# A four-layer graph network on one core: register reads ahead, half-row sums, 96-row loads, and a rewritten layer-1 node stage

## The chip, the cores and the metric

The kernel runs on one core of one Trainium2 chip. The metric is device time in microseconds of the whole kernel, the median of several runs.

## The reference

There are 6250 nodes with 256 features in float32, and 100000 edges that are sorted by destination. Four layers follow each other, each as `x = x + layer(relu(layernorm(x)))`. Layers 0 and 1 are the ones that matter here:

```python
support = x @ weight                                   # layer 0, 256 x 256
out = segment_sum(vals[:, None] * support[cols], rows) + bias

all_msg = einsum('nf,rfo->rno', h, weight)             # layer 1, 16 relations, each 256 x 256
all_gate = einsum('nf,rf->rn', h, gate_weight[..., 0])
msg = all_msg[rel_type, src] * norm * sigmoid(all_gate[rel_type, src])[:, None]
agg = relu(segment_sum(msg, dst))
```

In layer 0 the roles are swapped: messages are taken at the sorted index and summed at the random one, so they have to be sorted first. Layers 2 and 3 are graph attention over the same edges.

## The kernel before, in words

Nodes are laid out as 49 tiles of 128 rows; `t["x"]` and the workspace `t["agg"]` stay in SBUF through the whole program. Edges are cut into steps of at most 128 that belong to one destination tile, 8 steps (G) to a batch, 104 batches (NBAT). The program is a row of stages with a barrier of all engines between them.

**setup.** SyncE (SP) issues the loads of the five edge arrays into `raw`: 111 rows of 3584 bytes in one transfer (line 210) and the rest of 544 elements in another (L211), with chunk 0 of `x` (L204) after the first array. Then come the layer-0 weights and chunk 1 of `x`, the write of the arrays to `edge_blk` in DRAM (L218), and the other chunks of `x`. VectorE needs chunks 0 and 1 of `x` before it works out which block each step reads (L331 to L345), and GpSimd (POOL) then gathers the steps from `edge_blk` (L487). A loop over the 49 tiles normalises, transposes and multiplies, with the edge bookkeeping placed at certain tiles of it.

**sorted_edges** (layer 0's edges). The 104 batches are in 5 groups (10, 18, 26, 26, 24). For each batch TensorE makes 8 message blocks with a one-hot matrix and the tile that a register names (`messages`, L1195), ScalarE scales them (L943), and POOL scatters each of the 8 blocks to a table in DRAM that is sorted by the other index (L1260). The blocks of the group before come back four at a time, a quad: SP loads 520 KB (L905, a ring of 5), VectorE subtracts the tile's base (`localize`, L1072), ScalarE makes a one-hot matrix (L950, L953), TensorE multiplies in two pairs (`reduce`, L1205) into the two banks `p_red`, and VectorE adds the four rows of 256 to `x` at tiles that registers name (`add`, L1085). A dictionary `quad_at` spreads the quads over the batches; the last group's 60 quads (`last_quads`) come after the last batch. I call that the tail. TensorE reads the 8 tile numbers of a batch at its start (`tiles_of`, L100), VectorE the 4 of a quad in `add` (L1077):

```python
def add(q):
    _, tile = nc.values_load_multi_w_load_instructions(tile_i[0:1, g % 2, r:r + 4], ...)
    for k in range(4):
        if k % 2 == 0:
            dve.wait_ge(s["red_done"], 2 * q + (k // 2 + 1))
        freed(dve, s["added"], 4 * q + k)
        nc.vector.tensor_tensor(row, row, p_red[k // 2][:, k % 2 * F:(k % 2 + 1) * F], ALU.add).then_inc(s["added"], 1)
```

So each add waits for the one before it, and `reduce` waits until both adds of a bank are done.

**nodes(1)** (layer 1's nodes). It begins with 4 MB of weights into `agg` (L591) and the gate weights (L595); VectorE takes the statistics of all 49 tiles (L687) and six small steps (L690 to L695). A rolled loop follows, two tiles to an iteration. For a tile TensorE makes 2 transposes (L755), 2 gate products of 16 columns (L769) and 16 products of 512 columns (L775) into 4 banks; each product shows as two records. VectorE empties 4 of a tile's 8 pairs (L717) and ScalarE the other 4 (L668), and SP stores 2 MB per tile (L611).

**relation_edges** and the attention stages follow and are not touched. `relation_edges` adds its rows in halves already (L1338).

Of the kernel before, what the change touches and what calls it, by code (L numbers as in the profile page):

```python
# [12 lines left out]
F32 = mybir.dt.float32  # L13
# [7 lines left out]
P = 128  # L21
# [5 lines left out]
BP = 7  # L27
# [92 lines left out]
def setup(nc, t, ins):  # L120
# [8 lines left out]
    REST = E - FULL * BP * P  # L129
    BN = 9  # L130
# [6 lines left out]
    with ctx:  # L137
# [58 lines left out]
        with nc.Block() as block:  # L196
            @block.sync
            def _(sp):
# [8 lines left out]
                for k, a in enumerate(src_in):  # L207
                    if k >= 3:
                        a = a.bitcast(I32)
                    sp.dma_start(raw[0:FULL, k, :], a[0:FULL * BP * P].rearrange("(p j) -> p j", p=FULL)).then_inc(loaded[k], 16)  # L210
                    sp.dma_start(raw[FULL:NBP, k, 0:REST], a[FULL * BP * P:E].unsqueeze(0)).then_inc(loaded[k], 16)  # L211
                    if k == 0:
                        load_x(0)
                sp.dma_start(w[:, :, :], ins["L0_gnn_weight"].rearrange("(c p) o -> p c o", p=P)).then_inc(s["w_in"], 16)
                load_x(1)
                for j, k in enumerate(kept):
                    sp.wait_ge(loaded[k], 32)
                    sp.dma_start(blk[:, :, j, :], raw[0:NBP, k, :].rearrange("p (j e) -> p j e", e=P)).then_inc(s["blk_out"], 16)  # L218
# [79 lines left out]
            def _(dve):  # L298
# [30 lines left out]
                dve.wait_ge(loaded[0], 32)  # L329
# [22 lines left out]
                for k in (1, 2):  # L352
                    dve.wait_ge(loaded[k], 32)
# [148 lines left out]
def nodes(nc, t, ins, layer):  # L502
# [3 lines left out]
    name = f"n{layer}_"  # L506
    attention = layer == 2
    pairs = R // 2 if layer == 1 else 0
    ctx = ExitStack()
    with ctx:  # L510
        def sb(n, shape, dt=F32):
            return ctx.enter_context(nc.sbuf_tensor(name + n, shape, dt))

        sem = ctx.enter_context(semaphores(nc, name))
# [4 lines left out]
        weight = {1: "L1_gnn_weight", 2: "L2_gnn_W"}[layer]  # L519
        if layer == 1:  # L520
            w = t["agg"][:, :, :].rearrange("p t f -> p (t f)")[:, 0:2 * R * F].rearrange("p (c o) -> p c o", c=2)
        else:
            w = sb("w", [P, 2, F])
        stats = sb("stats", [P, NT, 6])
        mean, diff, var, std = (sb(n, [P, NT]) for n in ("mean", "diff", "var", "std"))
        rstd, shift = sb("rstd", [P, NT]), sb("shift", [P, NT])
        eps = sb("eps", [P, 1])
        h = sb("h", [P, 2, F])
        hT = sb("hT", [P, 2, 2, P])
        pT = [ctx.enter_context(nc.psum_tensor(name + f"pT{i}", [P, 512], F32)) for i in range(2)]  # L530
        if layer == 1:
            gate_w, gate, msg = sb("gate_w", [P, 2, R]), sb("gate", [P, 2, R]), sb("msg", [P, 2, R, F])
            pm = [ctx.enter_context(nc.psum_tensor(name + f"pm{i}", [P, 512], F32)) for i in range(4)]
            pg = [ctx.enter_context(nc.psum_tensor(name + f"pg{i}", [P, 512], F32)) for i in range(2)]
        else:
            pm = [ctx.enter_context(nc.psum_tensor(name + f"pm{i}", [P, 512], F32)) for i in range(2)]
        if attention:
            heads = 4
            bias, bias_in, biased = sb("bias", [P, F]), sem("bias_in"), sem("biased")
            att = sb("att", [P, 2, F])  # L540
            row = sb("row", [P, 2, W])
            act_h, weighed, score = sb("act_h", [P, F]), sb("weighed", [P, 2, F]), sb("score", [P, 2, H])
        weights_in, eps_set, chain, stat_done = sem("weights_in"), sem("eps_set"), sem("chain"), sem("stat_done")
        var_ready, std_ready, scale_ready = sem("var_ready"), sem("std_ready"), sem("scale_ready")
        normed, turned, copied, prod, taken, written = (both(n) for n in ("normed", "turned", "copied", "prod", "taken", "written"))
        gate_prod, scored = both("gate_prod"), both("scored")
        filled = [sem(f"filled{i}") for i in range(4)]
        emptied = [sem(f"emptied{i}") for i in range(4)]
        n_weights = {1: 2, 2: 3}[layer]

        def pipeline(eng, first, second):


            def pair(it):
                first(it, 1)
                second(it, 0)
                first(it + 1, 0)
                second(it, 1)

            first(0, 0)  # L560
            pair(0)
            with eng.Fori(1, NT // 2) as it:
                pair(it)
            second(NT // 2, 0)

        def pipeline_two(eng, first, between, second):

            def pair(it, last=False):
                first(it + 1, 0)
                between(it, 1)  # L570
                second(it, 0)
                if not last:
                    first(it + 1, 1)
                between(it + 1, 0)
                second(it, 1)

            first(0, 0)
            first(0, 1)
            between(0, 0)
            pair(0)  # L580
            with eng.Fori(1, NT // 2 - 1) as it:
                pair(it)
            pair(NT // 2 - 1, last=True)
            second(NT // 2, 0)

        with nc.Block() as block:
            @block.sync
            def _(sp):
                if layer == 1:
                    for c in range(2):  # L590
                        sp.dma_start(w[:, c, :].rearrange("p (r o) -> p r o", r=R),  # L591
                                     ins[weight][:, c * P:(c + 1) * P, :].rearrange("r p o -> p r o")).then_inc(weights_in, 16)
                    with nc.allow_non_contiguous_dma(reason="small gate weights"):
                        for c in range(2):
                            sp.dma_start(gate_w[:, c, :], ins["L1_gnn_gate_weight"][:, c * P:(c + 1) * P, 0].rearrange("r p -> p r")).then_inc(weights_in, 16)  # L595
                else:
                    sp.dma_start(w[:, :, :], ins[weight].rearrange("(c p) o -> p c o", p=P)).then_inc(weights_in, 16)
                if layer == 2:
                    a = ins["L2_gnn_att"]
                    for k in range(2):  # L600
                        sp.dma_start(att[:, k, :].rearrange("p (h d) -> p h d", h=4),
                                     a[0, :, k * 64:(k + 1) * 64].partition_broadcast(P)).then_inc(weights_in, 16)
                    sp.dma_start(bias[:, :], ins["L2_gnn_b"].partition_broadcast(P)).then_inc(bias_in, 16)

                def store(it, par):
                    i = it * 2 + par
                    if layer == 1:

                        for slot in range(4):
                            sp.wait_ge(emptied[slot], it * 4 + (2 * par + 2))  # L610
                        sp.dma_start(t["msg_table"].rearrange("(r t p) f -> t p r f", r=R, p=P)[at(i)].rearrange("a p r f -> (a p) r f"),  # L611
                                     msg[:, par, :, :]).then_inc(written[par], 16)
                    if attention:
                        sp.wait_ge(scored[par], it + 1)
                        sp.dma_start(t["head_table"].rearrange("(t p) f -> t p f", p=P)[at(i)].rearrange("a p f -> (a p) f"),
                                     row[:, par, 0:F + H]).then_inc(written[par], 16)

                store(0, 0)
                store(0, 1)
                with sp.Fori(1, NT // 2) as it:  # L620
                    store(it, 0)
                    store(it, 1)
                store(NT // 2, 0)
                sp.wait_ge(written[0], 16 * (NT // 2 + 1))
                sp.wait_ge(written[1], 16 * (NT // 2))

            if attention:
                @block.gpsimd
                def _(pool):
                    pool.wait_ge(bias_in, 16)  # L630
                    for i in range(NT):
                        pool.wait_ge(normed[i % 2], i // 2 + 1)
                        last = nc.gpsimd.tensor_tensor(t["x"][:, i, :], t["x"][:, i, :], bias[:, :], ALU.add)
                    last.then_inc(biased, 1)
                    pool.wait_ge(biased, 1)

            @block.scalar
            def _(act):
                act.wait_ge(eps_set, 1)
                act.wait_ge(var_ready, 1)  # L640
                nc.scalar.activation(std[:, :], var[:, :], ACT.Sqrt, bias=eps[:, 0:1]).then_inc(std_ready, 1)
                act.wait_ge(scale_ready, 1)

                def norm(it, par):
                    i = it * 2 + par

                    freed(act, turned[par], it)
# [32 lines left out]
            def _(dve):  # L680
# [63 lines left out]
                if attention:  # L744
                    dve.wait_ge(chain, n_links + NT * 5)
# [1589 lines left out]
```

## Time and profile before

| what | us |
|---|---|
| median of 3 runs (lowest, highest) | 5688.58 (5678.88, 5691.98) |
| the profiled execution's own time | 5684.57 |
| its span, first to last instruction | 5682.9 |
| TensorE / VectorE / ScalarE / GpSimd busy | 4072.8 / 3944.0 / 2519.4 / 3309.0 |
| matmul of the attention stages (L1989), busy | 1219.2 |
| scatters of layer 0 (L1260), busy | 808.6 |
| adds of layer 0 (L1085), busy | 451.0 |
| layer-1 node products (L775), busy | 686.6 |

No engine is busy throughout, as the stages have different limits, and a stage starts only when all engines have left the one before. So the profile is read by stage, each within its stretch of the timeline.

### The profile page before, as it was taken

To read this page: it belongs to the slowest core of one execution; us is meant where nothing else is said; L and a number is where in the kernel's file an instruction comes from. 1 tells how busy PE (TensorE), PEld (TensorE's weight loads), DVE (VectorE), ACT (ScalarE), POOL (GpSimd) and SP (SyncE) were. 2 spreads that over 40 slices of the span, in tenths; PEclk is the share of its full clock that TensorE was granted. 3 is DMA by queue.
4 is the path that set the end of the run, shared out by engine and by line. 5 is a ranking of instruction groups with operands and counts; after the bars stand their busy time and mean duration, and the time that the engine had idled before them with its cause. 6 is when DMAs were issued, how large, how long until landed. Compare 5 with 4: busy or idle time off the path is not lost. (4 is left out here: it accounts for less than half of the span.)

```text
span 5682.9 us, 77408 instructions
## 1 busy us (share of the span) xinstructions
PE 4072.8 (72%) x14423; PEld 2780.5 (49%) x14423; DVE 3944.0 (69%) x13033; ACT 2519.4 (44%) x7573; POOL 3309.0 (58%) x3523
## 2 busy tenths in 40 slices
PE   5677888897799996555655546766666577777774
PEld 3455666674444443444444434444444355555553
DVE  5566666675422224666666778888888789999998
ACT  3365667786322221000000345555554477777673
POOL 3667776770000003777777667777775477777772
PEclk9799999999999998777777778788878777777876
DMA  7899877786444444333333234444443355555553
GB/s 241 324 311 272 233 243 237 244 265 195 138 143 145 148 148 127 105 106 106 105 106 106 72 94 112 111 112 112 113 112 94 110 158 162 162 162 162 162 156 111
DMA packets 535053, 898.43 MB, mean 158 GB/s; under 512 B 73896, under 2 KB 395527, under 8 KB 529492
## 3 DMA queue, kind: packets, MB, share of 16 engines
q0 software_dynamic: 160304, 457.52, 27.4%
q1 hardware_dynamic: 374308, 436.30, 25.5%
q8 instruction: 122, 2.00, 0.1%
q14 instruction: 319, 2.61, 0.1%
HBM read 588.60 MB, written 308.81 MB: 158 GB/s over the span
## 5 line engine op out<-in xcount | busy, mean ns | idle before, releaser
L1665 POOL DMA_INDIRECT a_rows<-head_table,a_index x1664 | 1591.3, 956 | 530.4 <-issue 373.9
L1308 POOL DMA_INDIRECT e_rows<-msg_table,e_index x784 | 741.2, 945 | 1152.0 <-DMA e_index<-index_dram 913.5
L1989 PE MATMUL a_psum<-a_rows,a_S 128*128 128x272 f32 (+1 forms) x3328 | 1219.2, 527 | 69.5 <-DVE agg L1884 68.5
L1260 POOL DMA_INDIRECT sorted<-e_sent,e_index x832 | 808.6, 972 | 348.6 <-issue 193.6
L1989 PEld LDWEIGHTS a_psum<-a_rows,a_S 128*128 128x128 f32 x3328 | 824.7, 264 | 284.9 <-DVE agg L1884 114.7
L1353 PE MATMUL e_psum<-e_rows,e_S 128*128 x1664 | 586.1, 530 | 414.4 <-DVE e_S L1318 197.7
L1884 DVE TENSOR_TENSOR agg<-agg,a_psum 128x128 f32 (+2 forms) x3328 | 812.0, 284 | 76.7 <-PE a_psum L1989 59.8
L1353 PEld LDWEIGHTS e_psum<-e_rows,e_S 128*128 128x128 f32 x1664 | 450.0, 277 | 550.9 <-issue 455.5
L1085 DVE TENSOR_TENSOR x<-x,e_pred 128x256 f32 x1072 | 451.0, 421 | 348.8 <-PE e_pred L1205 195.0
L775 PE MATMUL n_pm<-agg,n_hT 128*128 128x512 f32 x1568 | 686.6, 596 | 0.0
L1205 PE MATMUL e_pred<-e_back,e_S 128*128 128x256 f32 x2144 | 564.5, 402 | 61.8 <-DVE x L1085 35.7
L1338 DVE TENSOR_TENSOR agg<-agg,e_psum 128x128 f32 x1664 | 382.2, 284 | 284.3 <-PE e_psum L1353 275.9
L1694 ACT ACTIVATE a_S<-col_no,a_stage 128x128 f32<-128x128 f32 x1664 | 508.0, 388 | 0.2
L1205 PEld LDWEIGHTS e_pred<-e_back,e_S 128*128 128x128 f32 x2144 | 410.3, 199 | 193.1 <-issue 98.9
L1195 PE MATMUL e_pmsg<-agg,e_ST 128*128 x1664 | 462.7, 414 | 39.7 <-ACT e_sent L943 39.2
L717 DVE TENSOR_TENSOR n_msg<-n_pm,n_gate 128x512 f32<-128x512 f32 x196 | 135.6, 692 | 492.2 <-PE n_pm L775 492.2
L1863 DVE TENSOR_TENSOR a_rows<-a_rows,a_bank_top 128x2048 f32<-128x2048 f32 x208 | 471.7, 2268 | 0.0
L943 ACT ACTIVATE e_sent<-e_pmsg,edges 128x256 f32<-128x256 f32 x832 | 343.0, 467 | 285.5 <-PE e_pmsg L1195 280.6
L775 PEld LDWEIGHTS n_pm<-agg,n_hT 128*128 128x128 f32 x1568 | 295.5, 191 | 351.9 <-issue 351.9
L1524 ACT ACTIVATE agg<-agg 128x1792 f32<-128x1792 f32 x6 | 10.2, 1694 | 1003.6 <-PEq L70 1003.6
L1972 PE MATMUL a_bank_join<-ident,a_join_up 1*72 1x1 f32 x208 | 35.7, 171 | 537.7 <-DVE a_join_down L1788 537.7
L1686 ACT COPY a_turned<-a_rows 128x64 f32<-128x64 f32 x208 | 62.1, 298 | 754.8 <-DMA a_rows<-head_table,a_index 754.8
(320 smaller groups left out, 5947.8 us busy)
## 6 DMA issues: line engine op xcount, KB each, us to landing
e_back<-sorted SPq DMA_DIRECT2D x268, 520.0 KB, 5.1
msg_table<-n_msg SPq DMA_DIRECT2D x49, 2048.0 KB, 7.5
a_loc_row<-loc_step SPq DMA_DIRECT2D x104, 512.0 KB
e_loc_row<-loc_half SPq DMA_DIRECT2D x104, 256.0 KB
a_rows<-head_table,a_index POOLq DMA_INDIRECT x1664
sorted<-e_back SPq DMA_DIRECT2D x24, 1040.0 KB
sorted<-zero SPq DMA_DIRECT2D x24, 1040.0 KB
sorted<-s_zeros POOLq DMA_DIRECT2D x16, 1040.0 KB
```

The source lines that it names most:

```text
L775: last = nc.tensor.matmul(pm[slot][:, :], hT[:, par, c, :], w[:, c, p * 2 * F:(p + 1) * 2 * F], start=c == 0, stop=c == 1)
L1085: nc.vector.tensor_tensor(row, row, p_red[k // 2][:, k % 2 * F:(k % 2 + 1) * F], ALU.add).then_inc(s["added"], 1)
L1195: last = nc.tensor.matmul(p_msg[i % 2][:, g % 2 * F:(g % 2 + 1) * F], ST[:, n % STR, g % 4 * P:(g % 4 + 1) * P], t["agg"][:, bass.ds(tile[ ...
L1205: last = nc.tensor.matmul(p_red[k // 2][:, k % 2 * F:(k % 2 + 1) * F], S[:, q % SR, k, :], back[:, q % BACK, k, 0:F], start=True, stop=True)
L1260: nc.gpsimd.indirect_dma_start(table(g)[:, :], bass.IndirectOffsetOnAxis(ap=index[:, b % 4, k:k + 1], axis=0), sent[:, b % 2, k, :], None) ...
L1308: nc.gpsimd.indirect_dma_start(rows[:, b % RING, :], None, t["msg_table"][:, :], bass.IndirectOffsetOnAxis(ap=index[:, b:b + 1], axis=0)). ...
L1353: last = nc.tensor.matmul(p_sum[g // 2][:, g % 2, :], S[:, b % 2, g, :], rows[:, bass.ds(slot[g], 1), :].rearrange("p a f -> p (a f)"), st ...
L1665: nc.gpsimd.indirect_dma_start(rows[:, u, g, 0:F + H], None, t["head_table"][:, :], bass.IndirectOffsetOnAxis(ap=index[:, u, g:g + 1], axi ...
L1694: last = nc.scalar.activation(S[:, u, g, :], t["col_no"][:, :], ACT.Abs, bias=stage[:, u, g, LOC:LOC + 1], scale=-1.0)
L1863: nc.vector.tensor_tensor(feats, feats, weight, ALU.mult).then_inc(s["weighed"], 1)
L1884: nc.vector.tensor_tensor(here[:, cols], here[:, cols], p_sum[g % 4][:, cols], ALU.add).then_inc(s["added"], 1)
L1989: nc.tensor.matmul(p_sum[g % 4][:, 0:WL], S[:, u, g, :], rows[:, u, g, 0:WL], start=True, stop=True).then_inc(s["sum_done"], 1)
```

## The change

It has four parts. (1) In `setup` each edge array is loaded in transfers of 96, 15 and 1 rows. (2) In `sorted_edges` the tile numbers are read earlier: VectorE reads those of quad q + 1 before it adds quad q (within a group), TensorE those of batch b + 1 after the second of a batch's four message groups. (3) Each added row of 256 is added in two halves of 128, each of which waits for the same half of the row before. (4) `nodes(1)` becomes `message_nodes`: its weights and the gate weights, laid out on every partition, are loaded in 9 transfers among the last quads; the gates are sums on VectorE over h times the gate weights; statistics come in two chunks (10 tiles, then 39 within the loop); there are 6 banks; VectorE empties 2 of 8 pairs and ScalarE 6; and all is unrolled.

```diff
@@ setup
-                    sp.dma_start(raw[0:FULL, k, :], a[0:FULL * BP * P]...).then_inc(loaded[k], 16)
+                    for lo, hi in ((0, EVEN), (EVEN, FULL)):
+                        sp.dma_start(raw[lo:hi, k, :], a[lo * BP * P:hi * BP * P]...).then_inc(loaded[k], 16)
@@ sorted_edges, SyncE
+                sp.wait_ge(s["msg_done"], NBAT * 4)
-                for q in last_quads:
+                for k, q in enumerate(last_quads):
                     load_quad(q)
+                    if k >= 8 and k % 4 == 0 and k < 8 + 9 * 4:
+                        load_message_weights(sp, nc, t, ins, k // 4 - 2)
@@ sorted_edges, VectorE
+                def read_tiles(q):
+                    if q >= NQ:
+                        return
...
+                    dve.wait_ge(s["tiles_set"], 2 * g + 2)
+                    _, tiles_read[q] = nc.values_load_multi_w_load_instructions(
...
                 def add(q):
+                    if q not in tiles_read:
+                        read_tiles(q)
+                    tile = tiles_read.pop(q)
+                    if q + 1 < NQ and quad_group[q + 1] == quad_group[q]:
+                        read_tiles(q + 1)
                     for k in range(4):
...
-                        freed(dve, s["added"], 4 * q + k)
-                        nc.vector.tensor_tensor(row, row, p_red[...], ALU.add).then_inc(s["added"], 1)
+                        for half in range(2):
+                            lo, hi = half * F // 2, (half + 1) * F // 2
+                            freed(dve, s["added"], 2 * (4 * q + k) + (half - 1))
+                            nc.vector.tensor_tensor(row[:, lo:hi], row[:, lo:hi], p_red[...], ALU.add).then_inc(s["added"], 1)
@@ sorted_edges, TensorE
-                            freed(pe, s["added"], 4 * q + k - 2)
+                            freed(pe, s["added"], 2 * (4 * q + k - 2))
...
-                    tile = tiles_of(nc, pe, t, b)
+                    tile = next_tile
...
+                        if i == 1 and b + 1 < NBAT:
+                            next_tile = tiles_of(nc, pe, t, b + 1)
@@ message_nodes, in place of nodes(layer=1)
+    PAIRS, BANKS, QUARTER = R // 2, 6, R // 4
+    CHUNKS = (slice(0, 10), slice(10, NT))
+    MORE = 6
+    BY_DVE = (2, 6)
...
+                def gates(i, q):
...
+                    nc.vector.tensor_tensor(part[:, n % 2, :, :], h[:, i % 3, :].unsqueeze(1).to_broadcast([P, QUARTER, F]),
+                                            gate_w[:, rels, :], ALU.mult).then_inc(s["multiplied"], 1)
+                    dve.wait_ge(s["multiplied"], n + 1)
+                    nc.vector.reduce_sum(total[:, i % 2, rels], part[:, n % 2, :, :], AX.X).then_inc(s["totalled"], 1)
...
+                copy(0)
+                for q in range(4):
+                    gates(0, q)
+                for i in range(NT):
+                    gates(i + 1, 0)
+                    gates(i + 1, 1)
+                    take(i, 2)
+                    for k in range(first + i * MORE, min(NT, first + (i + 1) * MORE)):
+                        bn(k)
...
+                    gates(i + 1, 2)
+                    copy(i + 1)
+                    gates(i + 1, 3)
...
+                    take(i, 6)
...
+                for i in range(NT):
+                    pe.wait_ge(s["copied"], i + 1)
+                    for p in range(PAIRS):
+                        m = i * PAIRS + p
+                        wait_emptied(pe, m - BANKS)
+                        for c in range(2):
+                            last = nc.tensor.matmul(pm[m % BANKS][:, :], hT[:, i % 2, c, :], w[:, c, p * 2 * F:(p + 1) * 2 * F], ...)
+                        last.then_inc(s["filled"], 1)
+                        if p == 4:
+                            turn(i + 1)
```

## Rows read from the trace of the kernel before

**Rows 1.** Windows: the tail and layer 1's nodes; columns in the first row.

```profile
core 0: us, PE busy (x) PEld busy (x) DVE busy (x) ACT busy (x) POOL busy (x), PEclk, DMA share, GB/s
...
1297.00:1461.00 164.00, 135.67 (x480) 83.01 (x480) 106.50 (x299) 118.96 (x299) 0.00 (x0) 0.98 0.67 189
1461.00:2200.00 739.00, 708.57 (x1862) 330.06 (x1862) 174.47 (x303) 193.74 (x492) 0.00 (x0) 0.98 0.43 145
```

**Rows 2.** Windows in setup: edge arrays in flight, then mostly `x`.

```profile
12.00:24.00 12.00, 0.63 (x2) 0.50 (x2) 4.52 (x17) 2.67 (x4) 0.00 (x0) 1.00 0.19 77
...
50.00:60.00 10.00, 8.48 (x47) 6.39 (x46) 7.67 (x23) 6.34 (x15) 2.67 (x3) 1.00 1.06 365
```

**Rows 3.** Timeline of setup: the write of the edge arrays in SyncE's queue.

```profile
25.69 14.00 SPq L218 DMA_DIRECT2D edge_blk<-s_raw  x4
```

**Rows 4.** Timeline of setup: VectorE's wait for chunk 1, POOL's first gather.

```profile
39.29 0.75 DVE L308 BATCH_NORM_STATS2 s_stats<-x 128x6 f32<-128x256 f32 x2 [18.62 <-DMA x<-in_x]
...
44.63 1.14 POOL L487 DMA_INDIRECT s_got<-edge_blk,s_block_of  x1 [40.87 <-DMA edge_blk<-s_raw]
```

**Rows 5.** Layer 0's scatters on POOL, and their waits without a releaser.

```profile
L1260 POOL DMA_INDIRECT sorted<-e_sent,e_index x832: 954/960/1435, 159.5 to 1290.1; - x167
...
  issue: 193.6, 600
```

**Rows 6.** Timeline of POOL: two of its seven long waits, 14 batches apart.

```profile
311.68 0.96 POOL L1260 DMA_INDIRECT sorted<-e_sent,e_index  x1 [7.17 <-ACT e_sent L943]
...
1231.66 0.96 POOL L1260 DMA_INDIRECT sorted<-e_sent,e_index  x1 [4.43 <-ACT e_sent L943]
```

**Rows 7.** Register reads of TensorE, and those of VectorE in `add`.

```profile
L100 PEldq TENSOR_LOAD <-tile_row x208: 587/592/2422, 153.4 to 5604.7; - x104
...
L1077 DVEq TENSOR_LOAD <-e_tile_i x268: 338/345/786, 275.5 to 1457.9; - x134
```

**Rows 8.** Timeline of the tail: VectorE's adds of a quad, then TensorE.

```profile
1386.26 0.99 DVE L1085 TENSOR_TENSOR x<-x,e_pred 128x256 f32 x2 [0.24 <-PE e_pred L1205]
1387.45 0.98 DVE L1085 TENSOR_TENSOR x<-x,e_pred 128x256 f32 x2 [0.21 <-DVE x L1085]
...
1388.74 0.99 DVE L1085 TENSOR_TENSOR x<-x,e_pred 128x256 f32 x2 [0.23 <-PE e_pred L1205]
...
1387.39 2.24 PE L1205 MATMUL e_pred<-e_back,e_S 128*128 128x256 f32 x8 [0.26 <-DVE x L1085]
```

**Rows 9.** The tail's adds, and its quad loads from issue to landing.

```profile
L1085 DVE TENSOR_TENSOR x<-x,e_pred x240: 420/421/423, 1301.4 to 1460.3; 128x256 f32 x120
...
DMA to landing us min/median/max: 3.4/3.6/4.7
```

**Rows 10.** Timeline of `relation_edges`: half-row adds (L1338).

```profile
2501.74 1.85 DVE L1338 TENSOR_TENSOR agg<-agg,e_psum 128x128 f32 x8 [0.73 <-PE e_psum L1353]
```

**Rows 11.** Timeline from the statistics to the first large product of layer 1.

```profile
1462.66 16.10 DVE L687 BATCH_NORM_STATS2 n_stats<-x  x49 [0.25 <-issue]
...
1483.53 1.03 PE L769 MATMUL n_pg<-n_gate_w,n_hT 128*128 128x16 f32 x4 [0.16 <-DVE n_hT L708]
...
1484.40 1.20 PE L775 MATMUL n_pm<-agg,n_hT 128*128 128x512 f32 x1
```

**Rows 12.** Timeline of TensorE over one tile of layer 1's nodes.

```profile
1702.02 13.98 PE L775 MATMUL n_pm<-agg,n_hT 128*128 128x512 f32 x32
...
1716.05 0.52 PE L769 MATMUL n_pg<-n_gate_w,n_hT 128*128 128x16 f32 x4
1716.42 1.96 PE L775 MATMUL n_pm<-agg,n_hT 128*128 128x512 f32 x4
```

**Rows 13.** VectorE: a product with a broadcast operand, a sum, a pair's emptying.

```profile
L1863 DVE TENSOR_TENSOR a_rows<-a_rows,a_bank_top x208: 2267/2268/2270, 3352.6 to 5614.9; 128x2048 f32<-128x2048 f32 x104
...
L394 DVE TENSOR_REDUCE s_split<-s_raw x1: 1085/1085/1085, 117.0 to 117.0; 128x7 f32<-128x896 f32 x1
...
L717 DVE TENSOR_TENSOR n_msg<-n_pm,n_gate x196: 690/692/693, 1488.1 to 2189.3; 128x512 f32<-128x512 f32 x196
```

More of the change, by code:

```diff
@@ L499, in _, with message_weights, load_message_weights, message_nodes @@
                 pool.wait_ge(t["filled"][0], 16 * FILL_FIRST)
[L502 to L508, printed above, removed]
+def message_weights(t):
+    flat_agg = t["agg"][:, :, :].rearrange("p t f -> p (t f)")
+    w = flat_agg[:, 0:2 * R * F].rearrange("p (c o) -> p c o", c=2)
+    gate_w = flat_agg[:, 2 * R * F:3 * R * F].rearrange("p (r f) -> p r f", f=F)
+    return w, gate_w
+def load_message_weights(sp, nc, t, ins, part):
+    w, gate_w = message_weights(t)
+    if part < 8:
+        c, r = part % 2, part // 2 * 4
+        sp.dma_start(w[:, c, r * F:(r + 4) * F].rearrange("p (r o) -> p r o", r=4),
+                     ins["L1_gnn_weight"][r:r + 4, c * P:(c + 1) * P, :].rearrange("r p o -> p r o")).then_inc(t["w1_in"], 16)
+    else:
+        with nc.allow_non_contiguous_dma(reason="gate weights, one column"):
+            sp.dma_start(gate_w.rearrange("p r f -> p (r f)"), ins["L1_gnn_gate_weight"].rearrange("r f a -> (r f a)").partition_broadcast(P)).then_inc(t["w1_in"], 16)
+def message_nodes(nc, t, ins):
+    PAIRS, BANKS, QUARTER = R // 2, 6, R // 4
+    CHUNKS = (slice(0, 10), slice(10, NT))
+    MORE = 6
+    BY_DVE = (2, 6)
+    BY_ACT = tuple(p for p in range(PAIRS) if p not in BY_DVE)
+    w, gate_w = message_weights(t)
     ctx = ExitStack()
@@ L531, in nodes @@
[L531 to L584, printed above, removed]
+        rstd, shift, eps = sb("rstd", [P, NT]), sb("shift", [P, NT]), sb("eps", [P, 1])
@@ L588, in _ @@
             def _(sp):
[L589 to L635, printed above, removed]
+                for i in range(NT):
+                    sp.wait_ge(s["by_act"], (i + 1) * len(BY_ACT))
+                    sp.wait_ge(s["by_dve"], (i + 1) * len(BY_DVE))
+                    sp.dma_start(table_rows[i], msg[:, i % 2, :, :]).then_inc(stored[i % 2], 16)
@@ new lines, in _ @@
+                act.wait_ge(s["eps_set"], 1)
+                deviation(0)
+                norm(0)
+                norm(1)
+                for i in range(NT):
+                    act.wait_ge(s["totalled"], 4 * (i + 1))
+                    freed(act, s["by_dve"], len(BY_DVE) * (i - 1))
+                    nc.scalar.activation(gate[:, i % 2, :], total[:, i % 2, :], ACT.Sigmoid).then_inc(s["gated"], 1)
+                    act.wait_ge(s["gated"], i + 1)
+                    for p in BY_ACT:
+                        take(i, p)
+                        if p == BY_ACT[1]:
+                            norm(i + 2)
+                        if p == BY_ACT[2] and i == (NT - CHUNKS[0].stop + MORE - 1) // MORE:
+                            deviation(1)
```

252 lines of the change are left out of this document (115 added, 137 removed).

## The prediction

> **What bounds the kernel now.** I read the windows of the stages first, then for each stage the part's own lines: timeline, sources, waits. Four places bear on the change. In setup, POOL's first gather starts at 44.63 and is released by the landing of the edge arrays' write; VectorE's wait for chunk 1 of `x` ends at 39.29 [rows 4]. While the 111-row arrays are under way the DMA engines are busy for a share of 0.19 and move 77 GB/s; at 50 to 60 us the same engines move 365 GB/s [rows 2]. So setup's first 45 us are a queue behind few engines.
>
> In the batches of `sorted_edges` POOL sets the pace: 832 scatters from 159.5 to 1290.1 [rows 5], 808.6 us busy, and after each an idle 0.30 (193.6 us over 600 waits with no releaser). 808.6 + 831 x 0.30 is 1058 of 1131 us, so at most 73 us are waits for others. Seven of these come every 14 batches, 7.17 us the first and 4.43 the last [rows 6]; as their distance is fixed by POOL's own program and not by the quads, I count them (about 30 us together, if the seven lie near these two and below) as not the change's.
>
> In the tail (60 quads, first add 1301.4, last 1460.3 [rows 9]) POOL is idle [rows 1], and TensorE and VectorE hand two banks to each other: a pair of adds takes 0.98, the next pair comes 0.21 later, and TensorE starts again 0.14 after the first pair's end (1386.26 + 0.99, then 1387.39) [rows 8]. Quad to quad is 1388.74 - 1386.26 = 2.48 us; the mean of all is 159/60 = 2.65.
>
> In layer 1's nodes TensorE is busy 708.6 of 739 us at a granted clock of 0.98 [rows 1]: 14.40 us a tile (1702.02 to 1716.42), of which the gates take 1716.42 - 1716.05 = 0.37 [rows 12].
>
> **Setup.** The five arrays (1.94 MB) and chunk 0 (0.9 MB) take 25 us and more at 77 GB/s. At 365 they take 8, so they have landed by about 12 us. Then come the write (1.6 MB), the weights and chunk 1, 2.8 MB in all. At 365 GB/s that is 8 us and the gather starts at 20; at their present pace (from the write's issue at 25.69 [rows 3] to 44.63, 19 us) it starts at 31. I take the middle, 26, as part of these 19 us was the last arrays: gain 18, ends 12 and 24. The ten further issues on SyncE are ahead of all this, a few tenths each. VectorE's 5 us from chunk 1 to the gather stay covered by the write. The 96 rows are the point: the Trainium skill (DMA: Bandwidth & Descriptors, "Why a DMA increments its semaphore by 16 and not by 1") says that the number of engines is the largest up to 16 that divides the outer size, so 3 for 111 rows, 16 for 96 and 15 for 15; 3 of 16 is 0.19, and by that rule the trace agrees. The bound at the other end is that the five later chunks of `x` queue behind this and hold the tile loop back: then 12. If the low rate is not the shape's, setup gains nothing, and the sum below is 50, 5639.
>
> **The batches.** A read of registers takes 0.592 us on TensorE and 0.345 on VectorE [rows 7]. I take it that the read holds its sequencer wherever it stands, since in the new order VectorE's still stands between `localize` and the adds: gain 0 there, at most 0.345 x 268 = 92 us of VectorE's and 62 us (0.592 x 104) of TensorE's time, of which only what reaches POOL counts. The halves do save: eight take 1.85 us [rows 10] where four whole rows take 0.99 + 0.21 + 0.98 = 2.18 [rows 8], so 0.33 a quad, and 0.5 with the gap before the next pair; over 208 quads 70 to 100 us of VectorE. POOL can take back at most 73 - 30 = 43. VectorE is only late in some stretches of groups 2 to 4, so I take half, 22, with ends 0 and 43. The Trainium skill speaks against the halves: by VectorE: DVE Perf Modes ("The TRN2 errata") each instruction pays a fixed latency, and its add formula gives 0.29 us for 128 elements and 0.42 for 256, so two halves would cost 0.16 more than a row. The 0.231 us from half to half of rows 10 says that most of it overlaps the next one; by the page alone this term is 0.
>
> **The tail.** The loop is one pair's adds plus the way through TensorE: 0.99 + 1.49 = 2.48. With halves the pair takes 0.92 (half of 1.85), so 2.42, and 2.33 if the register read no longer stands in the way (its 0.16 beside the pair's 0.21 gap). A load must land within two quads less about 1.4 us, 3.4 at 2.4 a quad, and it takes 3.4 to 4.7, median 3.6 [rows 9]: the quad loads are late next, so I keep 2.45 plus the 0.15 by which the mean now lies above 2.5, 2.6 in all: gain 3. Against it stand the 9 weight transfers in the same queue: 8 of 512 KB, 1.4 us each at 365 GB/s, and 2 MB of gate weights, 5.7 us. Traffic in the tail is 189 GB/s [rows 1], so the small ones mostly fit in the room; the big one holds its follower back by some 4 us. Net 0; ends -15 (loop at 2.33, weights hidden) and +20 (each transfer in full, 17 us, and 3 more). The wait for `msg_done` on SyncE costs nothing: the loads queued behind it also wait for the last scatters, which come later.
>
> **Layer 1's start.** Now: 49 statistics of 0.329 us from 1462.66, then 5.6 us until the first product at 1484.40, of which 0.87 gates (from 1483.53) [rows 11]. Then: 10 statistics, 3.3 us, and 5.6 - 0.87 - 0.6 (one step fewer, narrower operands) = 4.1: first product at 1470.0, 14.4 earlier. The weights have landed in the tail. But the first gates are late. A product of 2048 elements takes 2.27 us, a sum of 896 takes 1.09 [rows 13]: 0.13 or 0.15 fixed and 1.04 ns an element. A quarter (4 relations, 1024 elements) is then 1.20 + 1.22 = 2.43 with the gap between, a tile 9.7. VectorE does tile 0's gates from 1469.9 to 1479.6, then half of tile 1's (4.9), a pair (0.69), six statistics (2.0), a quarter (2.4) and the copy (0.4): tile 1 can start at 1490.0, where TensorE alone would be ready at 1470.0 + 14.0 + 1.6 (its first products are slow now, 1.20 for the first [rows 11]) = 1485.6. Loss 4.4.
>
> **Layer 1's tiles.** TensorE: 14.40 - 0.37 = 14.03. VectorE: 9.7 + 2 x 0.69 + 0.4 = 11.5, and 13.5 in the seven tiles with statistics. It hides behind TensorE, by 0.5 us only in those; if that cover goes, each of the seven costs what it is over. ScalarE: 6 pairs in place of 4, under half of a tile. Gain 48 x 0.37 = 18. Stage: 14.4 - 4.4 + 18 = 28; ends 10 (quarters 10% slower so that seven tiles stall, and 5 us of gaps) and 33.
>
> **Sum.** 18 + 22 + 0 + 28 = 68 against the profiled execution's 5684.6 us (span 5682.9): 5616.6. The median of the runs is 4.0 above that execution, so 5621.
>
> **Rivals.** (a) Everything that waits is given back: registers read ahead are free, POOL runs at its 1058 us but for its own waits, the tail at 2.33. 22 + 43 + 15 + 30 = 110, 5579. For it: VectorE's saving is larger than POOL's waits. Against: waits of POOL's suppliers also come from groups' ends and landing loads. Chance 0.13.
>
> (b) Reads ahead and halves give nothing, as a read holds its queue wherever it stands and two halves take as long as a row: batches 0, tail +10 from the weights, setup 15, nodes 25. 30 less, 5659. For it: the read stands at the same place of VectorE's queue. Against: the 0.231 us a half of rows 10. Chance 0.15. The Trainium skill's VectorE: DVE Perf Modes ("The TRN2 errata") is on this side for the halves.
>
> (c) The tile loop of setup is held by `x`, and layer 1's first tiles stall on VectorE: with (b)'s tail the sum stays under 11 us, within 0.2%. 0.2% of the time, 11 us, is about what a measurement of this kernel can tell from no change. Chance 0.06.
>
> (d) Slower: VectorE becomes the bound of layer 1's nodes. The place is `gates`, the price 49 tiles times what it is over 14.40 us. With the other terms worth 18 + 22 + 10 = 50 it decides from 15.4 us a tile, that is a quarter of (15.4 - 1.8)/4 = 3.4 us in place of 2.43. If broadcast products and sums ran at half the speed of rows 13 (4.6 us a quarter), a tile would take 20.2, 49 x 5.8 = 284 more, and the kernel 5689 + 284 - 50 = 5923. Those rows, one with a broadcast operand, are the reason that I give it 0.04.
>
> That the change does not do what it says is (b), for the reads.
>
> **How the numbers follow.** My forecast, 5621, has 0.62; its own range is 5600 to 5645 (batches 0 to 43, tail, setup and nodes at mixed ends). To hold 8 in 10 it has to take in most of (a) or (b): 5582 to 5658, which leaves out (c), (d) and the far halves of (a) and (b), 0.2 together. Faster by over 0.2%: 0.62 + 0.13 + 0.15 = 0.90; within: 0.06; slower: 0.04.
>
> **What the profile would show.** Setup: POOL's first gather near 26 and not 44.6, with over 200 GB/s from 5 to 15 us; the first scatter (159.5 now) as much earlier. Batches: first to last scatter 1109 us in place of 1131. Tail: 2.6 us a quad and 156 us, halves at 0.23, one late quad load behind the gate weights. Nodes: first product 9 to 10 us after the last add, a hole of 4 us before tile 1, then 14.0 us a tile, VectorE near 12 busy in each. Wrong would be a tile over 14.4, a quarter over 2.6 us, a gather after 35 us, or a tail above 175 us.

## The result and the profile after the change

Before: 5683.73 us, median of 4 runs (5675.76 to 5691.98). After: 5620.98 us, median of 4 (5619.72 to 5622.19). The ratio is 0.989, 95% interval 0.9879 to 0.9902: faster, by 63 us. The two profiled executions differ by the same amount (spans 5682.9 and 5619.9), so their stages can be set against each other, in us:

| stretch | before | after | gain | forecast |
|---|---|---|---|---|
| start to first scatter | 159.5 | 141.3 | 18.1 | 18 |
| first to last scatter | 1131.5 | 1103.4 | 28.2 | 22 |
| last scatter to the tail's first add | 10.4 | 10.9 | -0.5 | 0 |
| tail, first to last add | 159.3 | 166.9 | -7.6 | 0 |
| last add to layer 1's first product | 23.7 | 8.4 | 15.3 | 14.4 |
| first to last product of layer 1 | 706.0 | 688.8 | 17.3 | 13.6 |
| the rest, unchanged code | 3492.5 | 3500.2 | -7.7 | 0 |

**Setup.** Two answers of the timeline: SyncE's write of the edge arrays and POOL's first gather. Below them are two windows.

```profile
10.44 0.89 SPq L220 DMA_DIRECT2D edge_blk<-s_raw  x1
```

```profile
25.40 1.14 POOL L489 DMA_INDIRECT s_got<-edge_blk,s_block_of  x1 [21.65 <-DMA edge_blk<-s_raw]
```

```profile
core 0: us, PE busy (x) PEld busy (x) DVE busy (x) ACT busy (x) POOL busy (x), PEclk, DMA share, GB/s
5.00:10.00 5.00, 0.00 (x0) 0.00 (x0) 0.07 (x1) 0.00 (x0) 0.00 (x0) 1.00 0.87 271
10.00:15.00 5.00, 0.00 (x0) 0.00 (x0) 3.23 (x13) 1.22 (x1) 0.00 (x0) 1.00 1.03 253
```

The engines' share is 0.87 where it was 0.19 [rows 2]. The write is issued 15.3 us earlier than in [rows 3], and the gather, released by the same write as in [rows 4], comes 19.2 us earlier.

**Batches.** POOL's scatters, by source:

```profile
L1229 POOL DMA_INDIRECT sorted<-e_sent,e_index x832: 954/960/1459, 141.3 to 1243.7; - x167
its engine sat idle before it (us, times) until:
  issue: 198.3, 592
  ACT e_sent L893: 122.2, 235
```

POOL's own part (busy 806.9, and a gap of 0.305 us after a scatter as the median of both profiles) is that of [rows 5]. What it waits beyond that fell from 69.8 to 43.3 us. The seven long waits of [rows 6] hold 30.2 us of it, 29.5 before, so the change took nothing from them.

**Tail.** An undisturbed quad, VectorE's view and then TensorE's, and the worst quad (VectorE):

```profile
1396.44 1.84 DVE L1051 TENSOR_TENSOR x<-x,e_pred 128x128 f32 x8 [0.41 <-issue]
1398.21 0.15 DVE L1022 TENSOR_TENSOR e_srcl<-e_back,e_tile_row 128x4 f32<-128x4 f32 x1
1398.75 1.84 DVE L1051 TENSOR_TENSOR x<-x,e_pred 128x128 f32 x8 [0.39 <-PE e_pred L1171]
```

```profile
1397.51 1.97 PE L1171 MATMUL e_pred<-e_back,e_S 128*128 128x256 f32 x8 [0.79 <-DVE x L1051]
1399.82 1.97 PE L1171 MATMUL e_pred<-e_back,e_S 128*128 128x256 f32 x8 [0.34 <-DVE x L1051]
```

```profile
1357.79 1.84 DVE L1051 TENSOR_TENSOR x<-x,e_pred 128x128 f32 x8 [0.42 <-issue]
1363.62 0.16 DVE L1022 TENSOR_TENSOR e_srcl<-e_back,e_tile_row 128x4 f32<-128x4 f32 x1 [3.99 <-DMA e_back<-sorted]
```

A quad takes 2.31 us where nothing disturbs it (2.49 in [rows 8]). But the 4.0 us wait at 1363.62 is for a quad load behind the 2 MB of gate weights. In the whole tail VectorE waits 16.7 us for quad loads. Before it was 4.5, and with halves but without the weights among the loads 8.1 (`halves_only` below).

**Layer 1's nodes.** VectorE and TensorE around the stage's start, then TensorE in a later tile:

```profile
1423.73 3.37 DVE L590 BATCH_NORM_STATS2 n_stats<-x 128x6 f32<-128x256 f32 x10
...
1448.82 1.22 DVE L621 TENSOR_REDUCE n_total<-n_part 128x4 f32<-128x1024 f32 x1
1449.96 0.42 DVE L628 COPY n_hT<-n_pT 128x256 f32<-128x256 f32 x1
```

```profile
1430.93 11.25 PE L722 MATMUL n_pm<-agg,n_hT 128*128 128x512 f32 x20 [0.68 <-DVE n_hT L628]
1442.02 0.38 PE L711 MATMUL n_pT<-ident,n_h 128*128 128x128 f32 x2
1442.24 5.32 PE L722 MATMUL n_pm<-agg,n_hT 128*128 128x512 f32 x12
1450.43 2.84 PE L722 MATMUL n_pm<-agg,n_hT 128*128 128x512 f32 x6 [2.87 <-DVE n_hT L628]
```

```profile
1710.29 0.38 PE L711 MATMUL n_pT<-ident,n_h 128*128 128x128 f32 x2
1710.51 13.90 PE L722 MATMUL n_pm<-agg,n_hT 128*128 128x512 f32 x32
1724.24 0.38 PE L711 MATMUL n_pT<-ident,n_h 128*128 128x128 f32 x2
```

TensorE had tile 0 done at 1447.6 and waited 2.87 us for VectorE's copy of tile 1, which stood behind the gates, a take and six statistics. From then on a tile takes 1724.24 - 1710.29 = 13.95 us, against 14.40 in [rows 12]; the other 0.08 is in the products themselves.

### The profile page after: what moved, and what is told of

Read it like the earlier page. It is cut to its first block and busy times, and to the rows that moved or that the text cites. A ratio compares the mean times of both kernels' runs of the same rounds, so it can differ in the third digit from the quotient of the medians.

```text
span 5619.9 us, 79177 instructions
## 1 busy us (share of the span) xinstructions
PE 4010.5 (71%) x14227; PEld 2739.5 (49%) x14227; DVE 4379.1 (78%) x14405; ACT 2602.2 (46%) x7772; POOL 3304.7 (59%) x3523
## 3 DMA queue, kind: packets, MB, share of 16 engines
q14 instruction: 350, 2.87, 0.2%
## 5 line engine op out<-in xcount | busy, mean ns | idle before, releaser
L1958 PE MATMUL a_psum<-a_rows,a_S 128*128 128x272 f32 (+1 forms) x3328 | 1210.2, 523 | 69.8 <-DVE agg L1853 68.9
L1229 POOL DMA_INDIRECT sorted<-e_sent,e_index x832 | 806.9, 970 | 322.1 <-issue 198.3
L1958 PEld LDWEIGHTS a_psum<-a_rows,a_S 128*128 128x128 f32 x3328 | 816.0, 262 | 288.3 <-DVE agg L1853 119.5
L1051 DVE TENSOR_TENSOR x<-x,e_pred 128x128 f32 x2144 | 491.7, 283 | 246.5 <-PE e_pred L1171 222.5
L1171 PE MATMUL e_pred<-e_back,e_S 128*128 128x256 f32 x2144 | 543.5, 398 | 80.1 <-DVE x L1051 45.5
L683 ACT ACTIVATE n_msg<-n_pm,n_gate 128x256 f32<-128x256 f32 x588 | 246.2, 470 | 398.8 <-PE n_pm L722 361.3
```

What stands on the lines that cost most here:

```text
L1051: nc.vector.tensor_tensor(row[:, lo:hi], row[:, lo:hi], p_red[k // 2][:, k % 2 * F + lo:k % 2 * F + hi], ALU.add).then_inc(s["added"], 1)
L1171: last = nc.tensor.matmul(p_red[k // 2][:, k % 2 * F:(k % 2 + 1) * F], S[:, q % SR, k, :], back[:, q % BACK, k, 0:F], start=True, stop=True)
L1229: nc.gpsimd.indirect_dma_start(table(g)[:, :], bass.IndirectOffsetOnAxis(ap=index[:, b % 4, k:k + 1], axis=0), sent[:, b % 2, k, :], None) ...
L1958: nc.tensor.matmul(p_sum[g % 4][:, 0:WL], S[:, u, g, :], rows[:, u, g, 0:WL], start=True, stop=True).then_inc(s["sum_done"], 1)
```

## The experiments

### One part alone

The first four kernels are the kernel before with one part of the change each. Each ratio, here and below, is to the kernel before, run beside it on the same chip; the medians of that kernel were 5679.33, 5685.53 and 5674.24 us on the three chips of these runs, so times in us are not compared from one run to another.

**loads_only**: `EVEN`, the two pieces of each edge array and the three waits at 48.

```
+ for lo, hi in ((0, EVEN), (EVEN, FULL)):
+     sp.dma_start(raw[lo:hi, k, :], ...).then_inc(loaded[k], 16)
```

> The kernel before, with only the edge arrays' loads cut at row 96. Theory (the shape sets the pace of these loads): POOL's first gather moves from 44.6 to 25 or 26 us, the first scatter from 159.5 to about 141, and the rest keeps its lengths (first to last scatter 1131, tail 159), so the time falls by 18 us, to a ratio of 0.997. Rival 1 (the pace is that of a queue at the start of the kernel, whatever the rows): first gather at 43 or later, ratio 1.000. Rival 2 (the batches' waits grow by what setup gives): first gather at 26, but first to last scatter 1140 or more and a gain under 8 us.

Measured: 5653.62 us, ratio 0.996 (0.9946 to 0.9974). First gather 26.10, first scatter 139.8 in place of 159.5, tail 159.4. The shape's theory holds, and setup's gain isn't swallowed by the batches (1118.7).

**halves_only**: the inner loop over two halves in `add`, and the counts that go with it.

> The kernel before, with only the sums of a row made as two parts of 128 elements. Theory (half of a row is ready for the next one while the other half is still under way): eight halves take 1.85 us in place of 2.18 for four rows, an undisturbed quad of the tail falls from 2.49 to 2.42 us (4 us in all), first to last scatter falls by 10 to 20 us from 1131; the time falls by 14 to 24. Rival (two halves take as long as a row, 0.29 + 0.29 against 0.42): tail 2.49 or more a quad, first to last scatter 1131 or more, no gain.

Measured: 5650.22 us, ratio 0.9957 (0.9942 to 0.9971). Eight halves take 1.85 us, an undisturbed quad 2.31 and not the 2.42 expected, the tail 154.6, first to last scatter 1097.4. By the ratio the halves alone give 24 us (by the medians 29), the upper end of what was expected, and all of the 2.31 is theirs.

**reads_only**: `read_tiles` one quad ahead on VectorE, `next_tile` on TensorE.

> The kernel before, with only the tile numbers read into registers one quad ahead (VectorE) and half a batch ahead (TensorE). Theory of the prediction (a read holds its queue wherever it stands): first to last scatter stays at 1131 within 4 us, a quad of the tail at 2.49, gain 0. Rival (the read of the next quad is done while the engine waits anyway, and the first add of a quad no longer waits for its numbers): an undisturbed quad at 2.40 or less, first to last scatter 8 to 20 us less, and a gain of 10 to 25 us.

Measured: 5677.37 us, ratio 0.9999 (0.9989 to 1.0008); a quad of the tail 2.50. First to last scatter was 1119.0, 12 less than in the profile of before; the time says that this isn't a gain, and the spread below says why.

**nodes_only**: `message_nodes` and its weights in the tail, all else as before.

> The kernel before, with only layer 1's nodes rewritten (gates on VectorE) and their weights loaded during the last quads. Theory: from the last add to the first large product 8.4 us in place of 23.7, the first tile 3.5 us longer than before, then 13.95 us a tile in place of 14.40: 32 us gained in this stage. The tail grows from 159 by the weights: 8 to 12 us. Net gain 20 to 24. Rival 1 (the weights cost the tail nothing, and what it lost in the changed kernel is the price of reads or halves): tail 159 to 162, net gain 30 to 33. Rival 2 (VectorE binds the tiles): a tile over 14.4.

Measured: 5653.49 us, ratio 0.9952 (0.9936 to 0.9969). Last add to first product 8.4, first to last product 690.4, tail 168.5. Without halves and reads the tail still grows by 9.2 us: the weights' price. The trace's sum is 15.3 + 15.6 - 9.2 = 21.7 us, as expected; the ratio is 27. The four ratios together come to 1.3%, the whole change to 1.1%, which their intervals allow.

The reads were also taken out of the changed kernel:

> The changed kernel, with the tile numbers read again where the kernel before reads them. Theory (a read holds its queue wherever it stands): quad of the tail 2.31, first to last scatter 1096 to 1112, time 5621 within 5 us, ratio to the kernel before 0.989. Rival (reads ahead help once the halves have made VectorE's loop shorter): quad of 2.40 or more, 10 to 25 us slower than the changed kernel, ratio 0.991 or more.

Measured: 5614.80 us, ratio 0.9894 (0.9877 to 0.991), as with them; a quad 2.31, first to last scatter 1099.9. Reading ahead gives nothing that shows in either kernel; the interval of reads_only leaves room for some 6 us.

### What a read costs

**reads_twice**: in the kernel before, VectorE's read stands in a loop of two.

> The kernel before, with VectorE's read of a quad's four tile numbers made twice, in all 268 quads. Theory (a read takes 0.345 us of the queue, and VectorE's queue sets the loop of the tail: last add, read, add): a quad of the tail 2.83 in place of 2.49, the tail 172 to 180 us in place of 159; in the batches 208 x 0.345 = 72 us more of VectorE's time, of which 40 to 66 show in first to last scatter; 50 to 85 us slower, ratio 1.009 to 1.015. Rival (the engine has the read ready while it works on other things, so that its place and number do not matter): quad 2.49, ratio 1.000.

```profile
L1078 DVEq TENSOR_LOAD <-e_tile_i x268: 337/344/795, 276.1 to 1442.0; - x134
```

Measured: 5675.58 us, ratio 1.0 (0.9989 to 1.0012). But the trace shows 268 reads, as many as in [rows 7]. The second read, whose numbers nothing uses, isn't in the program that ran. So this says nothing on the price of a read; it is one more look at the kernel before, and its first to last scatter was 1114.7.

### Why halves save

**halves_chained**, on the changed kernel:

```
- freed(dve, s["added"], 2 * (4 * q + k) + (half - 1))
+ freed(dve, s["added"], 2 * (4 * q + k) + half)
```

> The changed kernel, but each half row waits for the end of the half just before it, and not for the one before that. Theory (the halves save because one runs into the next; a chained row costs 0.42 + 0.15 to 0.21 us): each half costs 0.28 + 0.15 to 0.21, eight of them 3.4 to 3.9 us in place of 1.84, a quad of the tail 3.6 to 4.1 us, the tail 215 to 245 us, first to last scatter 1100 to 1200, and the kernel 50 to 190 us slower than the changed one. Rival (half the width is what saves, whatever the order): 1.9 to 2.0 us for eight, tail and time unchanged.

```profile
1600.52 1.58 DVE L1051 TENSOR_TENSOR x<-x,e_pred 128x128 f32 x4 [0.38 <-issue]
1602.31 1.57 DVE L1051 TENSOR_TENSOR x<-x,e_pred 128x128 f32 x4 [0.21 <-DVE x L1051]
```

Measured: 5970.07 us, ratio 1.0501 (1.048 to 1.0522). Four chained halves take 1.57 us, so from start to start (1.57 - 0.29)/3 = 0.43; in the changed kernel it is (1.84 - 0.28)/7 = 0.22. A whole row started 0.57 after the last (0.99 - 0.42). The tail is 230.7, first to last scatter 1393.9. The theory on the order holds; its size for the batches was far too small. Eight halves take 1602.31 + 1.57 - 1600.52 = 3.36 us for 1.84, so 208 quads 316 us more, and 290 of them appear. The Trainium skill (VectorE: DVE Perf Modes, "The TRN2 errata") charges each instruction a fixed latency. An estimate by its add formula is 0.29 us for 128 elements; the record of one half (0.28) agrees. What the chain decides is whether the next half can start inside that time.

### The shape of the loads

**cut_at_97**, on the changed kernel: `EVEN = 97`, so pieces of 97 and 14 rows.

> The changed kernel, with the edge arrays cut at row 97 and not at 96 (97 and 14 rows). Theory (the number of DMA engines is the largest up to 16 that divides the rows, so one for 97): the five main loads, 1.7 MB, go through one engine at about 26 GB/s (the 77 GB/s of 111 rows were three), 65 us; busy share near 0.06 while they are alone, POOL's first gather at 75 to 95 us, the kernel 45 to 65 us slower than the changed one. Rival (any two pieces are as good as any other, or what counts is that each transfer is shorter): first gather at 25 to 27, time unchanged.

```profile
core 0: us, PE busy (x) PEld busy (x) DVE busy (x) ACT busy (x) POOL busy (x), PEclk, DMA share, GB/s
...
30.00:40.00 10.00, 0.00 (x0) 0.00 (x0) 0.00 (x0) 0.00 (x0) 0.00 (x0) 1.00 0.08 31
40.00:50.00 10.00, 0.00 (x0) 0.00 (x0) 0.00 (x0) 0.00 (x0) 0.00 (x0) 1.00 0.06 26
```

Measured: 5681.66 us, ratio 0.9992 (0.9982 to 1.0002): one row more gives back the whole change. The first gather comes at 85.8. The share is 0.06 to 0.08, little above one engine of 16. The rule of the Trainium skill (DMA: Bandwidth & Descriptors, "Why a DMA increments its semaphore by 16 and not by 1") gives one engine for 97, a prime; so the trace agrees with it at 111, 96 and 97 rows.

### The tail's weights and the first tiles

**weights_last**, on the changed kernel:

```
- for k, q in enumerate(last_quads):
-     load_quad(q)
-     if k >= 8 and k % 4 == 0 and k < 8 + 9 * 4: ...
+ for q in last_quads:
+     load_quad(q)
+ for part in range(9):
+     load_message_weights(sp, nc, t, ins, part)
```

> The changed kernel, with all nine transfers of layer 1's weights issued behind the last quad's load and not among the quad loads. Theory (the tail lost its time to these transfers, each of which holds the quad load behind it): the tail falls from 166.9 to the 154.6 of the halves alone. The last quad load lands 10 us before the tail's end, the 6 MB take 17 us at 365 GB/s and land about 7 us behind the tail's end; the first large product comes 8.4 to 10 us after the last add. Gain on the changed kernel 10 to 12 us, ratio to the kernel before 0.987. Rival (the tail is longer for reads ahead or the granted clock, 0.94 in place of 0.98): tail 163 or more, gain under 4.

```profile
core 0: us, PE busy (x) PEld busy (x) DVE busy (x) ACT busy (x) POOL busy (x), PEclk, DMA share, GB/s
...
1410.00:1420.00 10.00, 1.81 (x8) 0.97 (x6) 6.43 (x27) 1.49 (x4) 0.00 (x0) 0.67 0.96 356
1420.00:1430.00 10.00, 8.60 (x15) 3.72 (x15) 8.89 (x9) 1.19 (x1) 0.00 (x0) 0.65 0.00 0
```

Measured: 5606.06 us, ratio 0.9857 (0.9841 to 0.9874). Tail 154.3, first product 9.15 us after the last add (8.45). The weights (356 GB/s) land while the first statistics run, and cost 0.7 in place of 12.6 us. The tail isn't the same in each execution: five profiles with halves and with the weights among the loads have 162.8 to 166.9 us (mean 165.2), three with halves and no weights there 154.3 to 154.6. So 12.6 is the upper end of what the weights cost, and 10.7 the mean. First to last product took 690.2 us here, 1.5 more than in the changed kernel; the last section says why.

**first_tiles**, on the changed kernel: for i = 0, `copy(1)` stands ahead of `take(0, 2)` and the statistics.

> The changed kernel, with VectorE's copy of tile 1's transposed rows put ahead of the take of tile 0's third pair and of the six statistics. Theory (that copy, at 1449.96, held TensorE for 2.9 us, which had tile 0's products done by 1447.6): no hole between tile 0 and tile 1, tile 0 takes 16.6 us in place of 19.5, the later tiles 13.95; gain 2.9 us. Rival (the wait moves on, as the take of pair 6 or the second sigmoid then comes late): tile 0 plus tile 1 take 33.5 us as now, no gain. A gain of 3 us is too small for the times; it is read from the trace.

```profile
1445.12 13.90 PE L725 MATMUL n_pm<-agg,n_hT 128*128 128x512 f32 x32
1458.85 0.38 PE L714 MATMUL n_pT<-ident,n_h 128*128 128x128 f32 x2
1459.07 5.32 PE L725 MATMUL n_pm<-agg,n_hT 128*128 128x512 f32 x12
1466.35 4.13 PE L725 MATMUL n_pm<-agg,n_hT 128*128 128x512 f32 x9 [1.97 <-DVE n_hT L628]
```

Measured: 5619.45 us, ratio 0.9882 (0.9865 to 0.9898). Tile 0 takes 16.43 us in place of 19.49, as the theory says, but tile 1 takes 16.08 in place of 14.06: the wait moved on to the copy of tile 2. Tiles 0 and 1 together 32.5 in place of 33.55. Neither theory had this in full: 3.1 us gained, 2.0 given back.

**both_fixes**: these two edits, and the later statistics begun one tile later.

> The changed kernel, with layer 1's weights behind the last quad's load, the copy of tile 1 ahead of tile 0's first take, and the 39 later statistics begun one tile later (six a tile in tiles 1 to 7). Theory (VectorE comes late by what it does ahead of the copies of tiles 1 and 2; with the copy moved alone, 2.6 us of waiting came back before tile 2): no hole before tile 1 nor before tile 2, tiles 0 and 1 together 30 to 31 us in place of 33.5, first to last product 686 in place of 688.8, tail 154 to 155; 13 to 16 us less than the changed kernel, ratio to the kernel before 0.9855 to 0.987. Rival (the wait moves on again to tile 3 or to the second lot of scales): first to last product 688 or more, no more than the weights' gain.

Measured: 5596.56 us (5584.15 to 5604.34), ratio 0.9867 (0.985 to 0.9883). Tail 154.4, tiles 0 and 1 together 31.0, first to last product 686.2. In the trace the two fixes give 12.5 - 0.7 + 2.6 = 14.4 us. The time shows the larger one, since the interval of weights_last lies below that of the changed kernel; the interval of both_fixes overlaps it by 0.0004, and whether 2.6 us more are real can only be read from the trace.

### VectorE's cover

**gates_doubled**, on the changed kernel: each quarter's product is computed twice.

> The changed kernel, with each quarter's product of the gates computed twice into the same place before its sum. It prices VectorE's cover in layer 1's nodes. Theory (VectorE needs 11.4 to 11.6 us of a tile's 13.95, and 4 x 1.25 more makes it the bound): a tile takes 16.3 to 16.6 us, 18.3 to 18.6 in the seven with six statistics, TensorE waits for VectorE's copy; the stage is 120 to 145 us longer, ratio to the kernel before 1.010 to 1.015. Rival (VectorE has more room than its busy time says, or TensorE slows as well by a lower granted clock, as it now has holes): a tile under 15 us, or over 17.5.

```profile
1702.70 5.32 PE L725 MATMUL n_pm<-agg,n_hT 128*128 128x512 f32 x12
1709.90 10.55 PE L725 MATMUL n_pm<-agg,n_hT 128*128 128x512 f32 x20 [1.88 <-DVE n_hT L631]
...
1726.00 8.85 PE L725 MATMUL n_pm<-agg,n_hT 128*128 128x512 f32 x20 [0.19 <-DVE n_hT L631]
```

Measured: 5733.42 us, ratio 1.0103 (1.0083 to 1.0123). A tile takes 1726.00 - 1709.90 = 16.1 us (18.1 in tiles 1 to 5, each with six statistics beside it), a little less than expected, and first to last product 812.6, 124 more than the changed kernel. Take away the added 4 x 1.25 and VectorE needs 11.1 and 13.1 of 13.95: it hides with 2.9 and 0.9 us to spare.

## Why the prediction was right, and where it was not

The time came out as forecast (5621 against 5620.98), closer than the steps deserve. The sum of the steps was 68 us and the trace has 63: the tail, forecast at 0, and the unchanged rest, which had no term, took 15 us, and batches and nodes gave 11 more than forecast. That these nearly cancel is luck. The 4 us by which the median lay above the profiled execution before made up for the rest; after, the profiled execution (5621.94) is 1 above its median.

**Setup, 18: right in mechanism and size.** 18.1 in the trace, 19.7 in loads_only. The rows' number sets the pace; 97 rows show it from the other side. The size was the middle of two estimates: the write's issue to the gather took 15.0 us (10.44 to 25.40), between the 8 and the 19 from which it was made.

**Reads, 0: right in size.** Two pairs of kernels show no difference. That a read holds its queue wherever it stands was the reason given. It is not shown: the one run meant to price a read didn't hold a second one.

**Halves in the batches, 22: right, and better than the first comparison says.** The profile after shows 28.2, but the length of this stretch varies from one execution to the next. The five profiles with whole rows (before, loads_only, reads_only, nodes_only, reads_twice) have 1114.7 to 1131.5, mean 1121.7. The eight with unchained halves (the changed kernel and seven more) have 1093.3 to 1108.6, mean 1102.2. That is 19.5 us, and the profile of before was the longest of its five. The step that held was to cap the gain by what POOL can take back, and not by VectorE's 70 to 100 us. That half of the room would come back was a guess, and the room was read from one profile: POOL's waits beyond its own pace are 69.8 us in that of before, but 60.6 in the mean of the five, and 42.4 in the mean of the eight. Slowed by 316 us, VectorE passes on 290; freed of 71 us, only 20. The forecast's 0.231 us from half to half is 1.85/8; from start to start it is 0.22, which changes nothing.

**The tail, 0: wrong by 8 us, inside its ends.** Two steps failed. The loop was taken as one pair's adds and a way through TensorE of 1.49. But the last three quads before, which have no `localize`, take 2.39 = 2 x (0.98 + 0.21), 0.10 less than those with it. So VectorE's own chain of four rows set the pace. With halves a quad takes 2.31 with `localize` or without, TensorE's 1.97 and one wait of 0.34, and the reads have no part in it. So the own gain is 4.7 (halves_only: 154.6), not 3. The mis-sized term is the weights: "the small ones mostly fit in the room" and 4 us for the big one came to some 3 us. They cost 9.2 us in nodes_only and 12.3 on top of the halves in the changed kernel's profile (8.2 to 12.3 over five profiles). The loads were late next, as forecast; transfers put among them were then paid to a half and up to seven tenths of the 17 us that they were estimated to take alone.

**Nodes, 28: right in mechanism, 32.6 in size.** Start 15.3 for 14.4. The hole before tile 1 was 2.9 us for 4.4, mostly as TensorE itself needed 16.6 us for tile 0 and not 15.6; tile 1 started 0.5 us earlier than forecast. A tile takes 13.95 and not 14.03, over 48 tiles nearly 4 us more. The quarters (2.39 us for 2.43) stay hidden.

**Rivals.** (a), everything given back at 5579, fell by the reads and by the tail. (b) is half true: reads give nothing, halves do; its tail of +10 for the weights was closer than the forecast's 0, since the tail grew by 7.6. (c) fell with loads_only. (d) did not occur, and gates_doubled reached its state: at 16.1 us a tile the kernel is slower than before. Its limit of 15.4 us lies between the two kernels measured, and isn't tested closer.

## What to carry to other kernels

Split a DMA so that its outer size divides among all engines, and look at the busy share: 0.19 or 0.06 with nothing else going on is a queue behind few engines. Where instructions on one engine must follow each other through memory, two independent halves can cost less than a whole, if each waits only for the half that it truly needs. Before you tuck transfers in among loads that are already just in time, look for a stretch a few us further on in which the queues are empty, and compare changed stages over several profiles before a difference of 1% is given a cause.

## What was not expected

A stall that is removed can come back one tile later: `first_tiles` won 3.1 us in tile 0 and lost 2.0 before tile 2.

The rest of the kernel was 7.7 us longer in the changed kernel's profile, 6.2 of it between the first and the last product (L1989 before, L1958 after) of the last attention stage, whose code is the same. Over all 14 profiles this stretch took 1065.3 to 1075.2 us. It may be more than spread: the rest took 3491.8 to 3493.2 us in the five kernels that keep `nodes(1)`, and 3496.8 to 3500.2 in seven of the nine with `message_nodes` (3487.6 and 3492.6 in the others). So some 5 us of the change's gain may be lost far behind it; by what stays open.

Tile 0 of layer 1 runs at a low granted clock after TensorE's pause of 8 us: 0.51 of full speed in the first 5 us of products, 1.00 in the next 5, so at the lower of its two levels (1.2 and 2.4 GHz) at first. Windows of the changed kernel (columns as above):

```profile
1430.93:1435.93 5.00, 5.00 (x6) 2.13 (x7) 4.93 (x5) 0.37 (x1) 0.00 (x0) 0.51 0.00 0
1435.93:1440.93 5.00, 5.00 (x13) 2.28 (x12) 4.93 (x5) 0.53 (x2) 0.00 (x0) 1.00 0.00 0
```

A hole before tile 1 can cost more than its length. In the changed kernel TensorE was idle for 2.87 us of the 5 from 1445.93, the clock stayed at 1.00 (the higher level), and tile 1 took 14.06. In nodes_only tile 0's products were done earlier and VectorE's copy no sooner: TensorE was idle for 3.75 us, the clock of the next 5 us was 0.66, a mean of time at either level, and tile 1 took 15.76. That is 1.7 us of the 690.4 in place of 688.8 there:

```profile
1486.23:1491.23 5.00, 1.25 (x3) 0.30 (x2) 4.97 (x10) 0.84 (x2) 0.00 (x0) 1.00 0.00 0
1491.23:1496.23 5.00, 5.00 (x9) 2.11 (x8) 4.93 (x6) 1.12 (x4) 0.00 (x0) 0.66 0.30 103
```

The length of the hole doesn't decide it. In weights_last the hole was shorter than in the changed kernel and the clock fell; in cut_at_97 it was longer and the clock stayed up. Below are the hole and the 5 us behind it, first of weights_last, then of cut_at_97:

```profile
1441.03 4.34 PE L722 MATMUL n_pm<-agg,n_hT 128*128 128x512 f32 x6 [2.58 <-DVE n_hT L628]
...
1441.54:1446.54 5.00, 5.00 (x10) 2.00 (x9) 4.93 (x6) 1.32 (x4) 0.00 (x0) 0.74 0.30 104
```

```profile
1513.71 3.70 PE L722 MATMUL n_pm<-agg,n_hT 128*128 128x512 f32 x8 [3.17 <-DVE n_hT L628]
...
1514.20:1519.20 5.00, 5.00 (x13) 2.28 (x12) 4.93 (x6) 2.38 (x6) 0.00 (x0) 1.00 0.30 102
```

Tile 1 took 15.56 us in weights_last and 14.06 in cut_at_97. Six profiles have a hole of 2.3 to 3.8 us before tile 1: in four of them (3.75, 3.60, 2.58 and 2.30 us) the clock fell, and in the other two (3.17 and 2.87 us) it stayed. What decides it is not shown.
